# Pairing the first two value groups of a round in a cross-attention kernel

**Profiler page.** One profiled execution on the slowest core, in us unless ns is written; L12 is line 12 of the kernel. 1 busy time (PEld: TensorE's weight loads), 2 busy tenths in 40 slices (PEclk: granted clock), 3 DMA queues, 4 the chain that ended last, 5 costly groups with the idle time before them and its releaser, 6 DMA issues.

```text
span 374.2 us, 5213 instructions; the slowest of 8 cores (373.9 to 374.9 us)
## 1 busy us (share of the span) xinstructions
PE 355.3 (95%) x1850; PEld 219.9 (59%) x1850; DVE 298.3 (80%) x441; ACT 204.5 (55%) x364; POOL 234.5 (63%) x93
## 2 busy tenths in 40 slices
PE   2999999999999999999999999999999999999992
PEld 2868899875465455536645654664443333578881
DVE  2686579968869997997998899797896639994984
ACT  4676494126755666665666666466765878440000
POOL 0000700002999999999999999999979859940000
PEclk9999999999999999999999999999999999999997
DMA  6999797201300400220040021012893600000131
GB/s 190 294 302 292 216 236 166 71 4 36 108 1 1 112 33 2 56 86 2 9 134 3 1 62 25 0 29 57 213 294 113 222 7 2 0 0 2 57 112 56
DMA packets 15741, 33.73 MB, mean 90 GB/s; under 512 B 3296, under 2 KB 4832, under 8 KB 15456
## 3 DMA queue, kind: packets, MB, share of 16 engines
q1 hardware_dynamic: 15712, 33.38, 31.0%
HBM read 22.75 MB, written 2.10 MB: 66 GB/s over the span
## 4 chain that ended last, share of the span: by engine, by line
PE 69%; DVE 18%; issue 5%; DMA 3%; SPq 2%; ACT 1%; DVEq 0%
PE sc_q L429 14%; PE sc_k L483 13%; PE out_misc L494 11%; DVE junk L847 8%; PE out_misc L388 8%; PE sc_q L574 4%; PE sc_k L454 3%; PE out_misc L454 3%; PE sc_k L574 3%; DMA x_raw<-xT 3%; PE sc_k L388 2%; PE out_misc L574 2%; PE sc_q L403 2%; DVE wo_hi L897 2%; PE out_misc L507 1%
## 5 line engine op out<-in xcount | busy, mean ns | idle before, releaser
L772 POOL TENSOR_TENSOR probs<-probs 128x1024 f32<-128x1024 f32 x84 | 215.1, 2581 | 57.5 <-PE out_misc L494 52.4
L697 ACT ACTIVATE probs<-sc_k 128x512 f32<-128x512 f32 x236 | 128.4, 597 | 76.7 <-PE sc_k L483 75.5
L847 DVE CUSTOM_DVE_ANT_0 junk<-sc_q,mask_q 128x1024 bf16<-128x1024 f32 x122 | 145.8, 1219 | 29.7 <-PE sc_q L429 28.7
L483 PE MATMUL sc_k<-q_stack,k_stack 98*128 98x512 f32 x236 | 84.0, 432 | 0.5 <-ACT probs L697 0.5
L429 PE MATMUL sc_q<-k_stack,q_stack 96*128 96x512 f32 x256 | 77.4, 401 | 3.0 <-DVE row_max L847 1.6
L483 PEld LDWEIGHTS sc_k<-q_stack,k_stack 98*128 98x128 f32 x236 | 39.8, 189 | 60.2 <-ACT probs L697 53.3
L494 PE MATMUL out_misc<-probs,v_sb 128*32 128x512 f32 x512 | 68.2, 604 | 0.1
L429 PEld LDWEIGHTS sc_q<-k_stack,q_stack 96*128 96x128 f32 x256 | 45.8, 189 | 17.9 <-DVE row_max L847 6.0
L763 POOL MEMSET k_stack<- 2x8192 f32 x1 | 6.9, 6933 | 39.7 <-DVE wv_lo L825 39.7
L888 DVE TENSOR_TENSOR probs<-probs 128x1024 f32<-128x1024 f32 x14 | 26.7, 1910 | 2.9 <-PE out_misc L494 2.9
L494 PEld LDWEIGHTS out_misc<-probs,v_sb 128*32 128x32 f32 x512 | 10.1, 107 | 20.4 <-issue 19.7
(11 more groups left out here) (110 smaller groups left out, 473.9 us busy)
## 6 DMA issues: line engine op xcount, KB each, us to landing
ctx_raw<-ctxT SPq DMA_DIRECT2D x16, 256.0 KB, 8.6
wq_raw<-wq SPq DMA_DIRECT2D x8, 512.0 KB, 3.5
q_stack<-q_out_hi SPq DMA_DIRECT2D x64, 64.0 KB, 2.0
wo_raw<-wo SPq DMA_DIRECT2D x8, 512.0 KB, 10.1
x_raw<-xT SPq DMA_DIRECT2D x4, 512.0 KB, 10.2
mask_q<-mask SPq DMA_DIRECT2D x4, 512.0 KB, 10.5
q_stack<-q_out_lo SPq DMA_DIRECT2D x32, 64.0 KB, 2.0
x_res<-x_rows SPq DMA_DIRECT2D x1, 2048.0 KB, 8.6
```

What stands on the lines that cost most here:

```text
L483: nc.tensor.matmul(k_bank(x, s, h), k_stack[0:R, x, s * P:(s + 1) * P], q_stack[x % 3][0:R, h], start=True, stop=True).then_inc(k_scored, 1)
L697: nc.scalar.activation(probs[:, s, h], k_bank(x, s, h), ACT.Exp).then_inc(exp_done, 1)
L772: nc.gpsimd.tensor_tensor(flat(to)[:, cols], flat(tile)[:, cols], flat(to)[:, cols], ALU.add).then_inc(key_added, 1)
L847: nc.vector.tensor_tensor_reduce(out=(early_junk if early and r % 2 else junk[r % 2])[:], in0=sc_q[r % 2][:], in1=mask_q[:, t], scale=1.0, ...
```

**Starting point.**

- time, median of 3 runs: 376.95 us
- profiled execution: time / span of the page: 376.88 us / 374.2 us
- spans of the 8 cores: 373.9 to 374.9 us
- TensorE matmul busy: 355.3 us, 95%
- VectorE busy: 298.3 us, 80%
- GpSimd busy: 234.5 us, 63%
- ScalarE busy: 204.5 us, 55%
- values, L494: 512 matmuls, 68.2 us busy
- maxima, L847: 122 in the group, 1219 ns each
- TensorE waits from 90 to 310 us: 2.8 us: 1.2 and 1.1 for VectorE, 0.5 for ScalarE

**Task.**

```python
def _gqa_forward(hidden_state, encoder_hidden_state, encoder_attention_mask, Wq, bq, Wk, bk, Wv, bv, Wo, bo, gamma, beta):
    ...
    q = hidden_state @ Wq + bq              # (4, 1024, 1024): 8 key heads x 4 groups x 32
    k = encoder_hidden_state @ Wk + bk      # (4, 1024, 256): 8 key heads x 32
    v = encoder_hidden_state @ Wv + bv
    ...
    scores = jnp.einsum('bkgld,bksd->bkgls', q, k) * scale
    scores = scores + encoder_attention_mask[:, :, None, :, :]
    attn = jax.nn.softmax(scores, axis=-1)
    out = jnp.einsum('bkgls,bksd->bkgld', attn, v)
    out = out.transpose(0, 3, 1, 2, 4).reshape(b, l, H)
    out = out @ Wo + bo
    x = out + hidden_state
    ...                                     # layer norm over the last axis, times gamma, plus beta
```

**Patch.** In step 1 of rounds 0 to 5 the values of tile 0 are no longer taken, and the first row and the projection quarter stand between key scores 1 and 2 instead of behind score 3. In step 2 of these rounds the values of tiles 0 and 1 follow each other. Rounds 6 and 7 keep their order.

```diff
+PAIRED = 6
...
                     if s > 0:
-                        times_v(x, s - 1)
+                        if s == 2 and x < PAIRED:
+                            times_v(x, 0)
+                        if s > 1 or x >= PAIRED:
+                            times_v(x, s - 1)
                         if x == LAST:
                             sum_last(s)
...
-                    if (x, s) == (0, 0):
+                    between = (x, s) == (0, 0) or s == 1 and x < PAIRED
+                    if between:
                         begin_ahead(x, s, rows)
                     if not wide(x, s):
                         score_k(x, s, 2)
                         score_k(x, s, 3)
-                    if (x, s) != (0, 0):
+                    if not between:
                         begin_ahead(x, s, rows)
```

**After the run.** Run time went up by 1.8%.

The changed kernel is slower: its time over that of the kernel before is 1.0185, interval 1.0156 to 1.0214, which makes 383.9 us of 376.95. The profiled executions took 383.98 us and 376.88 us. (The ratio leaves out the runs in which cores of a die had a lowered clock and were some per cent longer.) The forecast was 379.9 us.

A forecast was written before the change was run, and what follows sets the result against it. TensorE was taken to bound the rounds, streaming without a pause. Five rounds losing 0.66 us less 0.33 us saved in round 0 gave +3.0 us, so 379.9 us (0.8% slower), range 375.8 to 381.5 us.

The forecast's parts named there:

- The saving of two value groups in a row: Steps 1 and 2: a values group costs 1.21 us alone among scores, 0.88 us beside another; pairing saves about 0.33 us a round.
- The net loss in rounds 2 to 5: Step 1, rounds 1 to 5: TensorE waits for VectorE's maxima, late from the pair add; about 0.66 us lost a round.
- Round 1: Counted among the five rounds, 1 to 5, where the pair add meets step 0, at 0.66 us lost each.
- should save its 0.33 us: Round 0 has no pair add, so it was to gain the pairing's 0.33 us.
- Nothing later can give it back: After step 1's waits TensorE hardly waits, so the lost time stays in the total of +3.0 us.
- GpSimd's later start: GpSimd gets its first tiles later, but its sums are wanted only in step 4 of the next round; no cost counted.

**Why the prediction was too low.**

The main cause of the slowdown: tile 0's values, a group of TensorE matmuls, had stood in step 1 of each round while VectorE was behind with the maxima of earlier rows. With the group moved to step 2, TensorE waits in step 1 for these maxima. This costs 4.6 us over rounds 0 to 5 (221.23 against 216.59 us on core 7, whose clock stayed up), and on the slowest core another 3.0 us, as the waits of rounds 0 and 1 were followed by some 3 to 4 us at half clock, worth 1.55 us (29.37 against 27.82) and 1.62 us (34.96 against 33.34). With only the row and the quarter moved and the values left in step 1, the time was that of before, ratio 1.0013.

- **Direction, right.** The kernel was forecast slower by 0.8%, with 381.5 us as the upper bound, and is slower by 1.85%, 383.9 us.
- **The saving of two value groups in a row, put at 0.33 us a round, borne out where the wait is away.** With rounds 2 to 5 paired and VectorE's second half of the pair add (its sum of the last two exponential tiles) moved behind step 1's first maximum, step 1 with the values of step 2 took 6.17 us instead of 6.45, so 0.28 us less; sixteen paired matmuls stand as 187.35 to 189.20, 1.85 us. The change itself never shows this gain.
- **The net loss in rounds 2 to 5, put at 0.66 us a round for waits behind the pair add, right.** Measured: 0.73, 0.60, 0.77 and 0.62 us on core 7, 2.7 us in all; with these four rounds paired alone the kernel lost 3.1 us.
- **Round 1, mis-sized.** It was taken like rounds 2 to 5, 0.66 us, and cost 0.86 us where the clock stayed up, with waits of 0.76 and 0.41 us. In this round step 1 had been bound by VectorE already, as the row below the list shows.
- **Round 0 "should save its 0.33 us", as it has no pair add: wrong.** The pair add was read as the only cause of VectorE's delay. In round 0 VectorE starts 2.7 us after its last maximum, behind the branch on the mask flag, and the row two before step 1's first row is maxed only at 87.1 us (core 1); step 1's first row, moved up, waits 1.07 us for that. Instead of saving 0.33 us the round lost 1.0 us. Before the change the values stood there, at 86.17 (core 5), and no wait showed; the start of VectorE's row at 85.93 was in the trace, but the prediction rests on rows of a middle round alone. What takes VectorE those 2.7 us wasn't tried.
- **The clock, missing in the sum: the largest miss, 3.2 us.** The forecast's sum has no term for TensorE's clock, without a reason given. It fell to half in round 0 on four cores and in round 1 on five, and since the slowest core sets the time, the loss counts in full, though three cores had one such fall and two had none. It follows the waits, not the paired values: with round 1 paired and its waits in step 1 removed, by VectorE taking the second half of the pair add behind step 1's first maximum, all eight cores kept their clock and took 32.25 us there; and with nothing paired and only the second half of the pair add moved, it fell in round 6 on four cores, behind waits of 1.2 and 0.41 us. The Trainium skill, "TensorE: Matmul & The Clock Gate", section "What's actually happening", describes two levels, 1.2 and 2.4 GHz, set by how busy the engine has been of late; the trace agrees on the two levels, with granted clocks of 0.50 and 1.00 and matmuls 0.43 and 0.23 us apart. In the rounds of the changed kernel it fell though no single wait of TensorE was longer than 1.3 us.
- **"Nothing later can give it back", right.** Round 6, which isn't paired, takes 29.4 us before and after.
- **GpSimd's later start, rightly left out.** It waits up to 0.9 us for its first tiles in rounds 2 to 5, and TensorE's waits in these rounds name VectorE alone.

Before the change TensorE waited in step 1 of round 1 too (core 1):

```profile
120.79 0.73 PE L429 MATMUL sc_q<-k_stack,q_stack 96*128 96x512 f32 x2 [0.41 <-DVE row_max L847]
121.36 0.63 PE L483 MATMUL sc_k<-q_stack,k_stack 98*128 98x512 f32 x2
```

From that step's first key score, at 115.54, to step 2's, at 121.36, it is 5.82 us, and after the change, on core 7, 121.49 - 115.67 = 5.82 us as well. Taking the values out of this step saved nothing, so in step 2 they cost nearly all that such a group takes.

The sum as measured, on core 1: 1.0 + 0.86 + 2.6 us of net loss to waits in rounds 0, 1 and 2 to 5 (the first two taken from core 7), and 1.55 + 1.62 us of lowered clock, 7.6 us against 224.26 - 216.59 = 7.67.

**What to carry to other kernels.**

Work that looks movable in a saturated engine's order may be the filler of a wait that doesn't show, so ask of each round, the first one too, when the other engine's result would come without it. A wait of about a microsecond on TensorE can cost more than itself: behind the wait of 1.07 us the half clock took another 1.55 us, on some cores only, and the slowest core sets the time. And freeing one place by moving a neighbour's work only helps if that engine has room where the work goes: the second half of the pair add, moved by itself in four rounds, made the kernel 2.2% slower.

**What was not expected of the hardware.**

- Waits of about 1.0 to 1.3 us in one piece, or of 0.76 and 0.41 us one after the other, were followed by half clock on some cores and not on others of the same execution: round 0 on four of eight, round 1 on five of eight. Waits of 0.41 us, or of 0.2 to 0.3 and 0.41 us, as in rounds 2 to 5, never were, nor were single waits of 0.75 us where the pair add was moved. The wait's length alone doesn't decide between the cores: in round 0 the clock fell behind 0.98 us on core 3 and stayed behind 1.06 us on core 0. What does isn't shown.
- VectorE needed 2.7 us from its last maximum ahead of the rounds to the first one behind the branch, with its input ready.
- The two halves of the pair add are the same operation and took 1.33 and 2.27 us (core 7, round 3) while GpSimd was adding without a pause. The Trainium skill, "SBUF — State Buffer", section "Who interferes with whom", says that such an operation of VectorE with both inputs in SBUF contends with GpSimd's reads. The traces agree: with the second half moved and nothing paired, GpSimd stood idle waiting for it, and it took 1.22 us (core 1, round 3). What decides between 1.33 and 2.27 us isn't shown.

```profile
186.63 1.22 DVE L888 TENSOR_TENSOR probs<-probs 128x1024 f32<-128x1024 f32 x1
187.93 2.40 POOL L772 TENSOR_TENSOR probs<-probs 128x1024 f32<-128x1024 f32 x1 [2.07 <-DVE probs L888]
```
